# Self-attention logits on two strips of 64 array rows in a decoder-layer kernel

## The chip, the cores and the metric

The kernel runs on one core of a Trainium2 chip. The metric is the device time of one execution in microseconds (us), the median over several runs. A core has five engines that run side by side and meet at semaphores: TensorE (PE in the profile; PEld is its weight load), VectorE (DVE), ScalarE (ACT), GpSimd (POOL) and SyncE (SP, which here starts transfers).

## What is computed

One decoder layer on x of shape (32, 112, 256): self-attention with 16 heads of 16 dimensions, cross-attention to a context of 375 rows with 4 heads of 64 and a mask, and a feed-forward layer in which a router sends each token to one of 8 experts. Each part works on a layer-normed x and adds to it. The part that the change touches is

```python
q = (x @ Wq.T).reshape(N, S, H, hd).transpose(0, 2, 1, 3)
k = (x @ Wk.T).reshape(N, S, H, hd).transpose(0, 2, 1, 3)
v = (x @ Wv.T).reshape(N, S, H, hd).transpose(0, 2, 1, 3)
energy = jnp.einsum('nhqd,nhkd->nhqk', q, k)
attn = jax.nn.softmax(energy / jnp.sqrt(jnp.float32(hd)), axis=3)
out = jnp.einsum('nhql,nhld->nhqd', attn, v)
```

with N = 32 batches, S = 112 tokens, H = 16 and hd = 16.

## The kernel before

The kernel has two stages. The first is a loop over the 32 batches: both attentions and the router of a batch, after which its rows are scattered to memory by expert. The second runs 35 tiles of 128 sorted rows through the experts. The change lies in the first.

The loop is software-pipelined by hand. One round i works on several batches: N = i + 2 (first norm), S = i + 1 (self-attention's logits), C = i (self-attention's output, and the cross-attention's projections), L = i − 1 (the rest of the cross-attention), R = i − 2 and Q = i − 3 (router). Each engine has a function `iteration` that lists its steps in the order in which it issues them; semaphores carry the dependences, and there is no scheduler besides. Rounds 4 to 29 are a loop in hardware, those around them are written out with parts left off.

Self-attention's logits are made twice. Channels lie on the partitions: a chunk c holds 128 channels, that is 8 heads of 16 rows. To make the logits of a single head by a contraction over all 128 rows, VectorE writes an expanded q (`q_expand`, line 987): for each chunk eight copies of q's 112 columns, each multiplied by a 0/1 column of `head_of`, so that copy h keeps the rows of head h alone. Then, for each chunk:

- `self_max` (TensorE, line 474): eight bf16 matmuls, one for each head, on the upper halves of the fp32 words. The weights are one copy of q, the moving operand is k (112 columns). The outputs, 112 × 112 each, fill two PSUM banks of the pair U[c], four heads in each.
- VectorE takes the maxima of all eight heads (line 1013), and GpSimd writes their negatives on the diagonals of a bf16 matrix `neg_diag` (line 1312).
- `self_exp` (TensorE, lines 501 and 502): for each of the two banks an fp32 matmul of k (weights, 112 columns) with four copies of q (448 moving columns), and on top of it a bf16 matmul of ones with four diagonals, which takes the maxima off the logits. ScalarE then makes the exponentials from the pair (line 793), and later steps (`self_pv`, line 522) use them.

In TensorE's round the touched steps lie so: `x2_turn`, `self_max(S, 0)`, `q_proj(C)` (line 460), `self_max(S, 1)`, `pvx_turn`, `k_turn` (line 407, the helper of all transposes), `v(S)` (line 454), `q_turn`, `enc_turn`, `x3_turn` (407 again), `self_exp(S, 0)`, `out_proj(L)` (line 557), `router_red(R)` (line 572, with 16 weight columns), `self_exp(S, 1)`, `router_logits(R)` (line 577, with 16 rows), `cross_max(C, 0)` (line 492). `router_count` (lines 582 and 583) follows in the next round.

Of the kernel before, what the change touches and what calls it, by code (L numbers as in the profile page):

```python
# [24 lines left out]
ALU = mybir.AluOpType  # L25
# [3 lines left out]
P = 128  # L29
B, T, D = 32, 112, 256  # L30
S = 375
KT, KP = 3, 125
KC = D // P
H, HD = 16, 16
HC = P // HD
G, GD = 4, 64
E, F = 8, 1024
FC = F // P
# [16 lines left out]
def constants():  # L55

    half = GD // 2
    timescale = (np.float32(10000.0) ** (np.float32(2.0 / GD) * np.arange(half, dtype=np.float32))).astype(np.float32)
    def table(pos):
        rad = (pos.astype(np.float32)[:, None] / timescale[None, :]).astype(np.float32)  # L60
        s, c = np.sin(rad).astype(np.float32), np.cos(rad).astype(np.float32)
        return np.concatenate([c, c, -s, s], 1)
    ropeq = table(np.arange(S, S + T))
    ropek = table(np.arange(S)).reshape(KT, KP, 4 * half).transpose(1, 0, 2)
    p = np.arange(P)
    f = lambda a: np.ascontiguousarray(a, dtype=np.float32)
    misc = np.zeros((P, 8 + 8 + 28 + 8 + 36 + 36 + T), np.float32)
    misc[:, 0:8] = p[:, None] // HD == np.arange(HC)[None]
    misc[:, 8:16] = np.arange(E)[None] - E
    misc[:, 16:44] = P * np.arange(28)[None]  # L70
    misc[:, 44:52] = REGION * np.arange(E)[None]
    misc[:, 52:88] = np.arange(36)[None]
    misc[:, 88:124] = P * np.arange(36)[None]
    misc[:T, 124:124 + T] = (np.arange(T)[:, None] < np.arange(T)[None])

    token = np.concatenate([np.arange(B)[None] * T + p[:, None], B * T + p[:, None]], 1).astype(np.int32)
    pick = np.zeros((P, E, P), np.float32)
    for e in range(E):
        pick[3 * e:3 * e + 3, e] = 1.0
    return {"ropeq": f(ropeq), "ropek": f(ropek), "misc": f(misc), "pick": f(pick), "ident": f(np.eye(P)),  # L80
            "token": token}


def decoder(nc, a, out):
    with ExitStack() as ctx:
        def sb(name, shape, dt=F32):
            return ctx.enter_context(nc.sbuf_tensor(name, shape, dt))

        def psum(name, shape, dt=F32):
            return ctx.enter_context(nc.psum_tensor(name, shape, dt))  # L90
# [13 lines left out]
        x_over = (E * WE - EARLY - SELF) // D  # L104
        ident = sb("ident", [P, P])
        misc = sb("misc", [P, 124 + T])
        head_of = misc[:, 0:8]
        token = sb("token", [P, B + 1], I32)
        mean_rstd3 = sb("mean_rstd3", [T, B, 2])
        bias_rows = sb("bias_rows", [P, D], BF16)  # L110
# [3 lines left out]
        ones = sb("ones", [P, P], BF16)  # L114
# [25 lines left out]
        def carve(rows, shape, dt=F32):  # L140
            n = int(np.prod(shape))
            words = (n * (1 if dt == U8 else 2 if dt == BF16 else 4) + 3) // 4
            v = arena[0:rows, used[0]:used[0] + words]
            used[0] += words
            assert used[0] <= ARENA, used
            if dt != F32:
                v = v.bitcast(dt)[:, 0:n]
            names = "abc"[0:len(shape)]
            if len(shape) == 1:
                return v  # L150
            return v.rearrange("p (" + " ".join(names) + ") -> p " + " ".join(names),
                               **{k: s for k, s in zip(names, shape)})
# [9 lines left out]
        kT = carve(P, [KC, T])  # L162
# [38 lines left out]
        def over(rows, n):  # L201
            v = mem[0:rows, taken[0]:taken[0] + n]
            taken[0] += n
            assert taken[0] <= EARLY + SELF
            return v

        qexp = [over(P, HC * T).rearrange("p (h t) -> p h t", h=HC) for _ in range(KC)]
        prob = over(T, H * T).rearrange("p (h t) -> p h t", h=H)
        neg_diag = over(T, H * T // 2).bitcast(BF16).rearrange("p (h t) -> p h t", h=H)
        wqk, wv = (over(P, KC * n).rearrange("p (c n) -> p c n", c=KC) for n in (2 * D, D))  # L210
# [35 lines left out]
        U = [psum(f"pair{n}", [P, 2, NB]) for n in range(2)]  # L246
# [10 lines left out]
        qk_ps = b6[:, 0:4 * T].rearrange("p (k t) -> p k t", k=4)  # L257
# [146 lines left out]
        def _(pe):  # L404
# [58 lines left out]
            def top(ap):  # L463

                return ap.bitcast(BF16)[:, 1::2]

            def self_max(b, c):

                pe.wait_ge(Z["act_kT"], b + 1)
                pe.wait_ge(Z["dve_qexp"], KC * b + c + 1)  # L470
                if not isinstance(b, int) or b > 1:
                    pe.wait_ge(Z["act_xexp"], KT * (b - 1))
                for h in range(HC):
                    mm = pe.matmul(U[c][0:T, h // 4, (h % 4) * T:(h % 4 + 1) * T], top(qexp[c][:, h, :]),  # L474
                                   top(kT[:, c, :]), start=True, stop=True)
                mm.then_inc(Z["pe_smax"], 1)

            def q_turn(b):
# [17 lines left out]
            def self_exp(b, c):  # L496

                pe.wait_ge(Z["pool_D"], KC * b + c + 1)
                for n in range(2):
                    dst = U[c][0:T, n, 0:4 * T]  # L500
                    pe.matmul(dst, kT[:, c, :], qexp[c][:, 4 * n:4 * n + 4, :], start=True, stop=False)  # L501
                    mm = pe.matmul(dst, ones[0:T, 0:T],  # L502
                                   neg_diag[:, HC * c + 4 * n:HC * c + 4 * n + 4, :], start=False, stop=True)
                mm.then_inc(Z["pe_sexp"], 1)

# [8 lines left out]
            def self_pv(b, c):  # L514
# [5 lines left out]
                pe.wait_ge(Z["act_sexp"], KC * b + c + 1)  # L520
                for h in range(HC * c, HC * c + HC):
                    mm = pe.matmul(pvT_ps[:, h // PH, :], v1[:, h, :], prob[:, h, :],  # L522
# [66 lines left out]
            def iteration(i, N_on=True, S_on=True, C_on=True, L_on=True, R_on=True, Q_on=True):  # L589
# [23 lines left out]
                if S_on:  # L613
                    self_max(S, 0)
                if C_on:
                    q_proj(C)
                if S_on:
                    self_max(S, 1)
# [12 lines left out]
                if S_on:  # L631
                    self_exp(S, 0)
# [4 lines left out]
                if S_on:  # L637
                    self_exp(S, 1)
# [86 lines left out]
        def _(act):  # L725
# [64 lines left out]
            def self_exp(b, c):  # L790
                act.wait_ge(Z["pe_sexp"], KC * b + c + 1)
                act.wait_ge(Z["pe_pv"], b)
                act.activation(prob[:, HC * c:HC * c + HC, :].rearrange("p (a h) t -> p a (h t)", a=2),  # L793
                               U[c][0:T, :, 0:4 * T], ACT.Exp, scale=HD ** -0.5).then_inc(Z["act_sexp"], 1)
# [148 lines left out]
        def _(dve):  # L943
# [39 lines left out]
            def q_expand(b, c):  # L983

                dve.wait_ge(Z["act_kT"], b + 1)
                dve.wait_ge(Z["pe_sexp"], KC * b)
                dve.tensor_tensor(qexp[c], qk_ps[:, c, :].unsqueeze(1).to_broadcast([P, HC, T]),  # L987
                                  head_of.unsqueeze(2).to_broadcast([P, HC, T]), ALU.mult)\
                   .then_inc(Z["dve_qexp"], 1)

            def q_rope(b):
# [108 lines left out]
            def iteration(i, N_on=True, S_on=True, C_on=True, L_on=True, R_on=True, Q_on=True):  # L1100
# [10 lines left out]
                if S_on:  # L1111
                    q_expand(S, 0)
                if C_on:
                    apply2(C)
                if S_on:
                    q_expand(S, 1)
# [333 lines left out]
```

## Time and profile before

| | |
|---|---|
| median of 3 runs | 1069.91 us (1068.71 to 1071.03) |
| span of the profiled execution | 1070.0 us |
| TensorE, weight loads | busy 1004.2 us (94%), 779.2 us (73%) |
| VectorE, ScalarE, GpSimd | busy 548.0 (51%), 497.5 (47%), 286.4 us (27%) |
| self_exp's fp32 matmuls, line 501 | 256 records, busy 119.9 us |
| self_exp's bf16 matmuls, line 502 | 128 records, busy 45.2 us |
| self_max's matmuls, line 474 | 512 records, busy 38.1 us |
| q_expand, line 987 | 64 instructions, busy 69.5 us |

A record of a matmul lasts from its start to the end of the pipeline behind it, so records overlap, and the distance from one start to the next is what a matmul costs the stream. A mean of one instruction in a group is given in ns. The profile puts the idle time of an engine down to what ended it ("issue" where it shows no wait). A line of the timeline merges records of one group that follow each other: its first number is the start of the first, its second the time that they cover together.

### The profile page before, as it was taken

Reading aid. Unit: us, or ns where it says so; the run is one execution under the profiler, and the core shown is the slowest. Engines: PE = TensorE matmul, PEld = TensorE weight load, DVE = VectorE, ACT = ScalarE, POOL = GpSimd, SP = SyncE. Lnnn points to the kernel's source line nnn. Section 1 sums busy time; section 2 is a strip of 40 time slices with the busy share of each in tenths; the row PEclk is TensorE's granted clock in tenths of the full one; section 3 lists DMA queues with packets and bytes.
Section 4 is the critical chain, followed back from the end, with each engine's and each line's share of the span. In section 5 each row is a group of like instructions: output and inputs, shape, how many; then the busy total and the mean of one; then the engine's idle time right before and its main releaser. Section 6 shows DMA issues by size and latency. Waiting matters only on the chain.

```text
span 1070.0 us, 23425 instructions
## 1 busy us (share of the span) xinstructions
PE 1004.2 (94%) x6554; PEld 779.2 (73%) x6555; DVE 548.0 (51%) x1589; ACT 497.5 (47%) x1476; POOL 286.4 (27%) x466
## 2 busy tenths in 40 slices
PE   4899999999999999999999999998639999999994
PEld 3677677777677777677777777775239999999994
DVE  3567666667666766676766666665311111111110
ACT  1345544545544545544455544454114545554451
POOL 2223323323323323323233323222101122122121
PEclk9999999999999999999999999999559999999998
DMA  4222232222232222221111111143031111111110
GB/s 132 71 67 63 64 91 69 70 76 61 65 94 63 70 76 61 75 86 50 46 52 42 59 43 50 56 156 137 17 108 46 47 56 48 50 55 45 54 51 12
DMA packets 30489, 70.45 MB, mean 66 GB/s; under 512 B 4978, under 2 KB 13697, under 8 KB 30210
## 3 DMA queue, kind: packets, MB, share of 16 engines
q1 hardware_dynamic: 23874, 53.43, 16.5%
q0 software_dynamic: 6016, 15.68, 4.6%
q10 hardware_dynamic: 576, 1.05, 0.3%
q8 instruction: 12, 0.20, 0.1%
q14 instruction: 11, 0.09, 0.0%
HBM read 56.72 MB, written 14.32 MB: 66 GB/s over the span
## 4 chain that ended last, share of the span: by engine, by line
PE 91%; issue 1%; DVE 1%; DMA 1%; ACT 1%; SPq 1%; POOL 0%; POOLq 0%; ACTq 0%; DVEq 0%
PE pair L685 12%; PE bank L696 11%; PE pair L501 9%; PE bank L522 9%; PE pair L510 7%; PE bank L539 7%; PE bank L407 6%; PE bank L447 5%; PE bank L416 4%; PE bank L460 3%; PE bank L557 3%; PE bank L454 2%; PE pair L474 2%; PE pair L492 2%; PE pair L502 2%; PE pair L511 2%
## 5 line engine op out<-in xcount | busy, mean ns | idle before, releaser
L728 ACT ACTIVATE arena<-bank 128x224 f32<-128x224 f32 (+5 forms) x355 | 136.1, 404 | 316.6 <-PE bank L407 94.6
L685 PEld LDWEIGHTS pair<-arena 128*128 128x128 f32 x1120 | 134.7, 197 | 6.2 <-issue 4.5
L685 PE MATMUL pair<-arena 128*128 128x128 f32 x1120 | 135.1, 280 | 3.9 <-ACT arena L728 3.9
L696 PE MATMUL bank<-mem,arena 128*128 x560 | 126.8, 379 | 0.4 <-ACT arena L922 0.4
L1312 POOL TENSOR_SCALAR_AFFINE_SELECT mem<-arena 112x896 bf16<-112x896 f32 x64 | 64.7, 1011 | 221.9 <-DVE arena L1013 194.6
L501 PE MATMUL pair<-mem,arena 128*112 128x448 f32 x256 | 119.9, 549 | 0.0
L696 PEld LDWEIGHTS bank<-mem,arena 128*128 128x128 f32 x560 | 103.7, 190 | 13.6 <-issue 0.6
L522 PE MATMUL bank<-mem,arena 112*102 112x112 f32 x1024 | 110.3, 261 | 0.2 <-DVE arena L1176 0.2
L407 PE MATMUL bank<-ident,arena 112*128 112x112 f32 (+5 forms) x704 | 92.4, 254 | 16.3 <-DVE arena L954 12.0
L922 ACT ACTIVATE arena<-pair,arena 128x128 f32<-128x128 f32 x280 | 76.0, 384 | 60.3 <-PE bank L696 58.5
L522 PEld LDWEIGHTS bank<-mem,arena 112*102 112x102 f32 x1024 | 102.7, 168 | 0.5 <-DVE arena L1176 0.4
L407 PEld LDWEIGHTS bank<-ident,arena 112*128 112x128 f32 (+5 forms) x704 | 71.1, 130 | 42.8 <-issue 33.3
L510 PE MATMUL pair<-arena 65*125 65x448 f32 x192 | 91.9, 560 | 2.7 <-POOL neg_diagx L1321 2.7
L1386 POOL DMA_INDIRECT out_x<-out_row,out_token x35 | 34.7, 992 | 213.2 <-DVE out_token L1258 207.0
L1249 DVE COPY arena<-mem 128x1024 f32 x35 | 24.4, 696 | 120.5 <-PE pair L685 118.9
L1013 DVE TENSOR_REDUCE arena<-pair 112x8 f32<-112x896 f32 x64 | 69.4, 1086 | 28.8 <-PE pair L474 28.7
L793 ACT ACTIVATE mem<-pair 112x896 f32<-112x896 f32 x64 | 58.0, 907 | 56.1 <-PE pair L502 56.1
L539 PE MATMUL bank<-probx,arena 125*65 125x448 f32 x192 | 79.0, 547 | 0.6 <-ACT probx L805 0.6
L805 ACT ACTIVATE probx<-pair 125x448 f32<-125x448 f32 x96 | 52.2, 543 | 58.6 <-PE pair L511 58.6
L1257 DVE SCALAR_TENSOR_TENSOR out_row<-bank,arena 128x256 f32<-128x256 f32 x35 | 16.9, 484 | 115.2 <-PE bank L696 110.6
L987 DVE TENSOR_TENSOR mem<-bank,misc 128x896 f32<-128x896 f32 x64 | 69.5, 1088 | 0.1
L447 PE MATMUL bank<-arena,mem 128*128 128x112 f32 x512 | 64.2, 280 | 1.8 <-ACT arena L728 1.8
(141 smaller groups left out, 1576.6 us busy)
## 6 DMA issues: line engine op xcount, KB each, us to landing
arena<-in_ctx SPq DMA_DIRECT2D x32, 375.0 KB
ctxT<-in_ctxT SPq DMA_DIRECT2D x32, 375.0 KB, 3.0
mem<-in_w SPq DMA_DIRECT2D x20, 512.0 KB, 6.4
mem<-in_w SPq DMA_DIRECT2D x2, 3072.0 KB, 12.3
arena<-sorted_x POOLq DMA_DIRECT2D x35, 129.0 KB, 2.4
arena<-sorted_x SPq DMA_DIRECT2D x35, 128.0 KB, 2.1
mem<-in_x SPq DMA_DIRECT2D x32, 112.0 KB, 5.7
sorted_x<-pad SPq DMA_DIRECT2D x5, 257.0 KB, 3.8
```

The costliest lines, as they stand in the source:

```text
L407: return pe.transpose(dst, src, ident[0:rows, 0:rows])
L447: mm = pe.matmul(qk_ps[:, o, :], wqk[:, c, P * o:P * o + P], xnT[:, c, :], start=(c == 0), stop=(c == KC - 1))
L501: pe.matmul(dst, kT[:, c, :], qexp[c][:, 4 * n:4 * n + 4, :], start=True, stop=False)
L510: pe.matmul(dst, kxT[:, KP * t:KP * t + KP], qxT[:, :], start=True, stop=False)
L522: mm = pe.matmul(pvT_ps[:, h // PH, :], v1[:, h, :], prob[:, h, :], start=(h % PH == 0), stop=(h % PH == PH - 1 or h == H - 1))
L539: mm = pe.matmul(pvxT_ps, vx[:, t, :], probx[:, t, :], start=(t == 0), stop=(t == KT - 1))
L685: mm = pe.matmul(hT_ps[odd][:, k, :], w1_now[:, c, P * k:P * k + P], xsT[:, c, :], start=(c == 0), stop=(c == KC - 1))
L696: mm = pe.matmul(y_ps, hidT[:, k, :], w2[:, e, FC + k, :], start=False, stop=(k == FC - 1))
L728: return act.activation(dst, src, ACT.Copy)
L922: g = act.activation(hidT[:, k, :], hT_ps[odd][:, k, :], ACT.Gelu, bias=b1_now[:, k:k + 1])
L987: dve.tensor_tensor(qexp[c], qk_ps[:, c, :].unsqueeze(1).to_broadcast([P, HC, T]), head_of.unsqueeze(2).to_broadcast([P, HC, T]), ALU.mult)\
L1013: dve.tensor_reduce(nm[:, HC * c:HC * c + HC].rearrange("p (a h) -> p a h", a=2), U[c][0:T, :, 0:4 * T].rearrange("p a (h t) -> p a h t", ...
```

## The change

The expanded q has four copies instead of eight. `head_of` has four columns, and copy h keeps the rows of two heads: h in rows 0 to 63 and h + 4 in rows 64 to 127. A matmul on one half of the rows therefore sees a single head. `self_max` issues its eight matmuls on 64 rows each, alternating between the halves (the lower half writes the pair's first bank, the upper half its second). `self_exp` issues the two fp32 matmuls on 64 rows each, one behind the other, and then the two bf16 matmuls that take the maxima off; before, each bank had its fp32 and its bf16 matmul in turn. The outputs lie where they did.

```diff
+HQ = HC // 2
+ROWS = P // 2
...
-    misc[:, 0:8] = p[:, None] // HD == np.arange(HC)[None]
+    misc[:, 0:HQ] = p[:, None] // HD % HQ == np.arange(HQ)[None]
...
-        head_of = misc[:, 0:8]
+        head_of = misc[:, 0:HQ]
...
-        qexp = [over(P, HC * T).rearrange("p (h t) -> p h t", h=HC) for _ in range(KC)]
+        qexp = [over(P, HQ * T).rearrange("p (h t) -> p h t", h=HQ) for _ in range(KC)]
...
-                for h in range(HC):
-                    mm = pe.matmul(U[c][0:T, h // 4, (h % 4) * T:(h % 4 + 1) * T], top(qexp[c][:, h, :]),
-                                   top(kT[:, c, :]), start=True, stop=True)
+                for h in range(HQ):
+                    for n in range(2):
+                        rows = slice(ROWS * n, ROWS * n + ROWS)
+                        mm = pe.matmul(U[c][0:T, n, h * T:(h + 1) * T], top(qexp[c][rows, h, :]),
+                                       top(kT[rows, c, :]), start=True, stop=True)
                 mm.then_inc(Z["pe_smax"], 1)
...
                 for n in range(2):
-                    dst = U[c][0:T, n, 0:4 * T]
-                    pe.matmul(dst, kT[:, c, :], qexp[c][:, 4 * n:4 * n + 4, :], start=True, stop=False)
-                    mm = pe.matmul(dst, ones[0:T, 0:T],
+                    rows = slice(ROWS * n, ROWS * n + ROWS)
+                    pe.matmul(U[c][0:T, n, 0:4 * T], kT[rows, c, :], qexp[c][rows, :, :], start=True, stop=False)
+                for n in range(2):
+                    mm = pe.matmul(U[c][0:T, n, 0:4 * T], ones[0:T, 0:T],
                                    neg_diag[:, HC * c + 4 * n:HC * c + 4 * n + 4, :], start=False, stop=True)
                 mm.then_inc(Z["pe_sexp"], 1)
...
-                dve.tensor_tensor(qexp[c], qk_ps[:, c, :].unsqueeze(1).to_broadcast([P, HC, T]),
-                                  head_of.unsqueeze(2).to_broadcast([P, HC, T]), ALU.mult)\
+                dve.tensor_tensor(qexp[c], qk_ps[:, c, :].unsqueeze(1).to_broadcast([P, HQ, T]),
+                                  head_of.unsqueeze(2).to_broadcast([P, HQ, T]), ALU.mult)\
                    .then_inc(Z["dve_qexp"], 1)
```

## Rows read from the trace of the kernel before

**Rows 1.** The page, part 1: busy us, share of the span, instructions.
```profile
PE 1004.2 (94%) x6554; PEld 779.2 (73%) x6555; DVE 548.0 (51%) x1589; ACT 497.5 (47%) x1476; POOL 286.4 (27%) x466
```

**Rows 2.** The page, part 4: the chain that ended last, by engine.
```profile
PE 91%; issue 1%; DVE 1%; DMA 1%; ACT 1%; SPq 1%; POOL 0%; POOLq 0%; ACTq 0%; DVEq 0%
```

**Rows 3.** The page, part 2: TensorE's granted clock in tenths, 40 slices.
```profile
PEclk9999999999999999999999999999559999999998
```

**Rows 4.** Timeline of TensorE, one round earlier: start us, us covered, engine, line.
```profile
499.79 0.55 PE L492 MATMUL pair<-arena 65*112 65x375 bf16 x2
```

**Rows 5.** The same view: self_max's stretch of a round.
```profile
512.40 0.36 PE L407 MATMUL bank<-ident,arena 112*128 112x112 f32 x2
512.59 0.58 PE L474 MATMUL pair<-arena,mem 128*112 128x112 bf16 x8
513.20 1.12 PE L460 MATMUL bank<-wxq,arena 128*112 128x256 f32 x4
514.16 0.58 PE L474 MATMUL pair<-arena,mem 128*112 128x112 bf16 x8
514.58 0.71 PE L407 MATMUL bank<-ident,arena 65*112 65x65 f32 x7
```

**Rows 6.** The same view: from line 454 to self_exp of chunk 0.
```profile
515.13 1.03 PE L454 MATMUL bank<-mem,arena 128*112 128x256 f32 x4
516.00 1.02 PE L407 MATMUL bank<-ident,arena 112*64 112x112 f32 x8
516.86 0.92 PE L501 MATMUL pair<-mem,arena 128*112 128x448 f32 x2
517.62 0.35 PE L502 MATMUL pair<-mem,ones 112*112 112x448 bf16 x1
...
518.56 0.35 PE L502 MATMUL pair<-mem,ones 112*112 112x448 bf16 x1
518.75 1.03 PE L557 MATMUL bank<-wo,arena 128*112 128x256 f32 x4
```

**Rows 7.** The same view: line 572, self_exp of chunk 1, line 577 and behind.
```profile
519.71 0.56 PE L572 MATMUL bank<-arena 128*16 128x112 f32 x4
520.20 1.01 PE L501 MATMUL pair<-mem,arena 128*112 128x448 f32 x2
521.04 0.35 PE L502 MATMUL pair<-mem,ones 112*112 112x448 bf16 x1
...
521.99 0.35 PE L502 MATMUL pair<-mem,ones 112*112 112x448 bf16 x1
522.27 0.36 PE L577 MATMUL bank<-arena 16*112 16x8 f32 x2
522.56 0.55 PE L492 MATMUL pair<-arena 65*112 65x375 bf16 x2
522.95 0.35 PE L407 MATMUL bank<-ident,arena 112*128 112x112 f32 x2
...
524.67 0.50 PE L492 MATMUL pair<-arena 65*112 65x375 bf16 x2
525.01 0.17 PE L582 MATMUL bank<-onehot,tri 112*112 112x8 bf16 x1
```

**Rows 8.** q_expand's group (busy us, mean ns); line 474's waits for it (us, times).
```profile
L987 DVE TENSOR_TENSOR mem<-bank,misc 128x896 f32<-128x896 f32 x64 | 69.5, 1088 | 0.1
...
  DVE mem L987: 3.7, 1
```

**Rows 9.** Timeline of all engines, the same round; idle time and releaser in brackets.
```profile
513.20 0.70 PEld L460 LDWEIGHTS bank<-wxq,arena 128*112 128x112 f32 x4 [0.16 <-ACT arena L728]
...
515.84 0.42 DVE L1039 TENSOR_TENSOR arena<-bank,arena 112x256 f32<-112x256 f32 x1
...
517.39 1.03 POOL L1312 TENSOR_SCALAR_AFFINE_SELECT mem<-arena 112x896 bf16<-112x896 f32 x1 [1.96 <-DVE arena L1013]
...
522.38 0.92 ACT L793 ACTIVATE mem<-pair 112x896 f32<-112x896 f32 x1 [1.82 <-PE pair L502]
```

## Prediction

> **What bounds the kernel now.** I read the page's busy times first: TensorE is busy for 94% of the span [rows 1]; that alone proves little, since matmul records overlap in their pipeline. The chain of work that ended last settles it: 91% of the span is TensorE work, and every other engine has about 1% [rows 2]. So a nanosecond that leaves TensorE's stream is a nanosecond off the time, until another wait appears. The clock row is 9 in every slice of the attention stage, so TensorE runs at 2.4 GHz there [rows 3]. Then I read TensorE's timeline over one round of the loop. The rounds repeat with a period of 522.56 − 499.79 = 22.77 us [rows 4, 7], so one round speaks for all. What matters in it is the distance from the start of one group of records to the start of the next, not a record's own length, which contains the pipeline.
>
> The profiled span is 1070.0 us, the median of the timed runs 1069.91 us; I add my sum to the median as it is.
>
> **How a product shows.** Line 501 issues two products for each chunk, and each of them stands in the timeline as two records: an fp32 product is two weight loads with two matmuls. Such a product takes 517.62 − 516.86 = 0.76 us, 0.38 us for a record, and the bf16 product of line 502 behind it 518.75 − 518.56 = 0.19 us [rows 6]. Self_exp of one chunk is two of each, 1.89 us, and it lasts from 516.86 to 518.75 [rows 6]. Self_max of one chunk is eight bf16 records in 514.58 − 514.16 = 0.42 us [rows 5], 0.053 us each.
>
> **What a change of the array's shape costs.** The new matmuls use 64 rows, their neighbours more than 64, so TensorE has to change over. The trace has two neighbours of unusual shape, with 16 weight columns (line 572) and 16 rows (line 577), and both cost something at each end. Ahead of line 572 the four records of line 557 take 519.71 − 518.75 = 0.96 us, where the four of the same size on line 454 take 516.00 − 515.13 = 0.87 [rows 6, 7]: 0.09 us is lost. Ahead of line 577 one record of line 502 takes 522.27 − 521.99 = 0.28 instead of 0.19 us: 0.09 again [rows 7]. Behind line 572 its four records take 0.49 us where two of the same number of columns take 0.19 (512.40 to 512.59): 0.10 lost, and the next fp32 product takes 0.84 instead of 0.76 us, since its first weights are no longer loaded under the matmul ahead: 0.08 to 0.09 [rows 5, 7]. Behind line 577 the bf16 pair of line 492 takes 522.95 − 522.56 = 0.39 us instead of 525.01 − 524.67 = 0.34: a bf16 load exposed is 0.05 [rows 7]. So a change of shape costs 0.09 us, plus 0.09 for an exposed fp32 load or 0.05 for a bf16 one. No row shows 64 rows. The bound below is zero: the 64-column transposes that open the eight of line 407 follow line 454 with nothing lost (its four records take 0.87 us, 0.22 each, where line 557's took 0.09 more) [rows 6, 7]. I take 0.09, since a change in the number of rows is what line 577 shows.
>
> **What the strips give.** No row shows two matmuls on different rows at once. For the four fp32 records of a chunk, X, the bounds are 1.51 us (one behind the other, as now) and 0.76 us (the strips wholly side by side). Between them: the records in the trace start in the order of the program, and in that order come both records of strip 0 and then both of strip 1. The second record of strip 0 has to wait for the first, which holds the same rows, and so the first record of strip 1 starts only beside the second of strip 0. Three records' time remains instead of four: 3 × 0.38 = 1.13 us, or 1.22 if strip 1's first load (0.09) is not done ahead. I take the middle, 1.17. For self_max's eight records the weights alternate with the matmuls, and a load takes about as long as its matmul (0.05 each); I bound it by 0.42 us (no gain) and 0.25 us (pairs abreast, with the loads between).
>
> The Trainium skill, "TensorE: Matmul & The Clock Gate", Part 3, says that matmuls start and end strictly in program order, while those on different row groups run at once. The order of starts agrees with the trace; the running at once is shown by no row here. By that rule the three-record time would hold.
>
> **The sum, one round.**
> Self_max, chunk 0: now 513.20 − 512.59 = 0.61 us, of which 0.42 is work and the rest is TensorE's wait for ScalarE's copy ahead of line 460 (0.16 us shown) [rows 5, 9]. New: 0.09 + 0.05 to enter, 0.25 to 0.42, 0.09 to leave, 0.48 to 0.65 us; below 0.61 the wait remains. So 0 to +0.04; I take +0.02.
> Self_max, chunk 1: now 0.42. New: 0.14 + (0.25 to 0.42) + 0.09 + 0.05, that is +0.11 to +0.28. A part goes into existing slack: the eight transposes of line 407 take 516.86 − 516.00 = 0.86 us where 8 × 0.097 = 0.78 would do, as their middle waits for VectorE's line 1039, which ends at 516.26 [rows 6, 9]. That leaves +0.03 to +0.20; I take +0.10.
> Self_exp, chunk 0: now 1.89. New: enter 0.09 + 0.09, X, leave 0.09 + 0.05, then two bf16 products 0.38: 0.70 + X = 1.83 to 1.92, −0.06 to +0.03; I take −0.02.
> Self_exp, chunk 1: now 522.18 − 520.20 = 1.98 us, with the change of shape behind line 572 already in it. New: 0.09 + X + 0.14 + 0.38 = 1.74 to 1.83: −0.24 to −0.15; I take −0.19.
> Together −0.09 us a round, between −0.27 and +0.12. Times 32 batches: −2.9 us, between −8.6 and +3.8.
>
> **VectorE.** q_expand halves from 896 to 448 elements, at most 0.54 of its 1.09 us [rows 8]. In the loop this buys nothing: the records of line 474 waited for it only once in the whole run, for 3.7 us [rows 8]; I take that to be the first round, which has no other batch's work to hide it. There both chunks' expansions stand in series ahead of the maxima: at most 1.1 us, and with a fixed part in each I take 0.9 us, once.
>
> **Nothing else becomes late.** The two bf16 products that now follow both strips leave the signal to ScalarE at the end of the last, as now; no wait is added on any queue. GpSimd's diagonal for chunk 1 is done at 517.39 + 1.03 = 518.42, 1.8 us ahead of its product; ScalarE's exponential of chunk 1 ends at 523.30, 1.4 us before line 492 needs its pair [rows 7, 9]. A round shorter by a tenth uses up none of it.
>
> Forecast: 1069.91 − 2.9 − 0.9 = 1066.1 us; its own range is −9.7 to +3.3, 1060 to 1073 us.
>
> **The rivals.** (1) The strips run wholly side by side, X = 0.76. Self_exp then costs 1.46 and 1.37 us, −0.43 and −0.61; with self_max at its low end (0 and +0.03) a round gains 1.0 us: −32 − 0.9, 1037 us. Against it: no record in the trace starts ahead of its predecessor. The Trainium skill, "TensorEngine Tiling (Array Packing)", Theoretical Speedup, gives up to 2× for a contraction of 64 or less; by that rule this rival would come about, and no row here shows it.
> (2) Entering 64 rows costs nothing, as with the 64-column transposes, and the three-record time holds. Self_exp is 0.28 to 0.38 us shorter in each chunk, self_max 0 to 0.17 in chunk 1: about −0.75 a round, −24 − 0.9, 1045 us (1038 to 1051). Against it stand lines 572 and 577, with 0.09 us at each of their ends. The Trainium skill, the same page, Key Properties, says that changing the tiling mode drains TensorE; by that rule this rival is out, and the trace agrees for 16 rows and 16 columns, not for 64 columns.
> (3) Slower: the strips don't overlap, X = 1.51, so the change doesn't do what it says and only its changes of shape remain. Self_exp costs 2.21 and 2.12, +0.32 and +0.14; self_max +0.04 and +0.20; +0.70 a round, +22 − 0.9, 1091 us. The point at which the sign turns is X = 1.22: with the middle values for self_max the round changes by 0.12 + 0.70 + 0.61 − 1.89 − 1.98 + 2X. For it speaks that the trace has never two records side by side beyond their pipeline; against it that the two strips share neither rows nor PSUM banks.
>
> **How the numbers follow.** Chances: forecast 0.58, (1) 0.13, (2) 0.10, (3) 0.16, something unforeseen 0.03. About 0.2% (2.1 us) is what a measurement tells from no change. Within the forecast's own range (1060 to 1073) I give 0.60 to faster by more than that, 0.27 to the same, 0.13 to slower. Faster: 0.35 + 0.13 + 0.10 + 0.01 = 0.59; same 0.16 + 0.01 = 0.17; slower 0.07 + 0.16 + 0.01 = 0.24. The range leaves out (3) and the unforeseen and reaches from (1) to the forecast's upper end: 1036 to 1074.
>
> **What would show it.** Right: line 501's four records take 1.13 to 1.22 us from the first start to the end of the last, and the next record of line 502 starts 0.14 us later; line 474's records in chunk 1 begin 0.09 us later behind line 460. X near 0.76 shows (1), 1.51 shows (3), and line 502 starting at once behind line 501 shows (2). The prediction is wrong too if TensorE's granted clock falls below its present row in the loop, or if a round shows a new wait of more than 0.1 us.

## The result, and the profile after

The changed kernel takes 1037.85 us (1037.37 to 1038.49, four runs); the kernel before took 1070.47 us in the runs beside it. The ratio is 0.9697, with a 95% interval of 0.9682 to 0.9713: 32 us or 3.0% faster. The forecast was 1066.1 us, 4 us faster. The direction was right and the size was not, by a factor of eight; the time is the one that rival (1) gave, 1037 us.

The profiled execution has a span of 1036.6 us, 33.4 less than before. TensorE is as busy as it was in share, and still the chain (page of the changed kernel: parts 1, 2 and 4, and from part 5 the group of self_exp's fp32 matmuls with its busy us and mean ns):

```profile
PE 970.9 (94%) x6554; PEld 740.1 (71%) x6555; DVE 516.4 (50%) x1589; ACT 494.0 (48%) x1476; POOL 286.4 (28%) x466
PEclk9999999999999999999999999998569999999998
PE 90%; ACT 2%; issue 1%; DMA 1%; DVE 1%; SPq 1%; POOL 0%; POOLq 0%; ACTq 0%; DVEq 0%
L505 PE MATMUL pair<-mem,arena 64*112 64x448 f32 x256 | 65.4, 588 | 0.0
```

The share [rows 1] shows nothing of the gain, the group does: the same 256 records cover 65.4 us instead of 119.9. The clock row is 9 throughout the loop, as before [rows 3]. Where the time went stands in TensorE's timeline of one round. The columns are start, us covered, engine, line; lines moved down by two to five, so 478 is self_max, 505 and 507 are self_exp's fp32 and bf16 matmuls, 462 is q_proj, 409 the transposes, 562 out_proj, 582 router_logits, 496 cross_max.

```profile
498.12 0.55 PE L496 MATMUL pair<-arena 65*112 65x375 bf16 x2
...
510.74 0.36 PE L409 MATMUL bank<-ident,arena 112*128 112x112 f32 x2
...
511.54 1.12 PE L462 MATMUL bank<-wxq,arena 128*112 128x256 f32 x4
512.59 0.42 PE L478 MATMUL pair<-arena,mem 64*112 64x112 bf16 x8
512.94 0.76 PE L409 MATMUL bank<-ident,arena 65*112 65x65 f32 x7
513.54 1.03 PE L456 MATMUL bank<-mem,arena 128*112 128x256 f32 x4
514.40 0.93 PE L409 MATMUL bank<-ident,arena 112*64 112x112 f32 x8
515.27 1.01 PE L505 MATMUL pair<-mem,arena 64*112 64x448 f32 x4
516.21 0.59 PE L507 MATMUL pair<-mem,ones 112*112 112x448 bf16 x2
516.63 1.03 PE L562 MATMUL bank<-wo,arena 128*112 128x256 f32 x4
...
518.08 1.01 PE L505 MATMUL pair<-mem,arena 64*112 64x448 f32 x4
...
519.53 0.36 PE L582 MATMUL bank<-arena 16*112 16x8 f32 x2
519.82 0.38 PE L496 MATMUL pair<-arena 65*112 65x375 bf16 x1
```

A round is now 519.82 − 498.12 = 21.70 us instead of 22.77: 1.07 us less. From the fourth self_exp to the last there are 28 such rounds; they take 688.81 − 81.40 = 607.4 us where they took 721.75 − 84.31 = 637.4, which is 30.0 of the 33.4 us. About 2 us of the rest lie ahead of the first self_exp (20.83 us against 22.84, though a second profile of the changed kernel has 21.50), 0.9 in the three rounds behind it and 0.4 at the end. Within the round:

| stretch, start to start | before | after | change |
|---|---|---|---|
| transposes ahead of self_max 0, and it, up to q_proj | 513.20 − 512.40 = 0.80 [rows 5] | 511.54 − 510.74 = 0.80 | 0.00 |
| q_proj, self_max 1, seven transposes, up to v | 515.13 − 513.20 = 1.93 [rows 5, 6] | 513.54 − 511.54 = 2.00 | +0.07 |
| eight transposes ahead of self_exp 0 | 0.86 [rows 6] | 515.27 − 514.40 = 0.87 | +0.01 |
| self_exp 0, up to out_proj | 1.89 [rows 6] | 516.63 − 515.27 = 1.36 | −0.53 |
| self_exp 1, up to router_logits | 522.27 − 520.20 = 2.07 [rows 7] | 519.53 − 518.08 = 1.45 | −0.62 |

All of the gain is self_exp's. Its four fp32 records with their entry and exit take 516.21 − 515.27 = 0.94 us. With 0.09 for the exposed first load and 0.09 for the change of shape behind them, X is 0.76 us: the time of two records, where 1.17 was forecast. So the question of the experiments is why the strips overlap from the first record on, and what each half of the change brings.

### The profile page after: what moved, and what is told of

Same layout as the page of the kernel before. It is cut to its first block, busy times and chain, and to the rows that moved or that the text cites. A ratio compares the mean times of both kernels' runs of the same rounds, so it can differ in the third digit from the quotient of the medians.

```text
span 1036.6 us, 23425 instructions
## 1 busy us (share of the span) xinstructions
PE 970.9 (94%) x6554; PEld 740.1 (71%) x6555; DVE 516.4 (50%) x1589; ACT 494.0 (48%) x1476; POOL 286.4 (28%) x466
## 4 chain that ended last, share of the span: by engine, by line
PE 90%; ACT 2%; issue 1%; DMA 1%; DVE 1%; SPq 1%; POOL 0%; POOLq 0%; ACTq 0%; DVEq 0%
PE pair L690 13%; PE bank L701 11%; PE bank L527 9%; PE pair L515 7%; PE bank L544 7%; PE bank L409 6%; PE pair L505 5%; PE bank L449 5%; PE bank L418 4%; PE bank L462 3%; PE pair L507 3%; PE bank L562 3%; PE bank L456 3%; PE pair L496 2%; PE pair L516 2%; ACT arena L733 2%
## 5 line engine op out<-in xcount | busy, mean ns | idle before, releaser
L505 PE MATMUL pair<-mem,arena 64*112 64x448 f32 x256 | 65.4, 588 | 0.0
L449 PEld LDWEIGHTS bank<-arena,mem 128*128 128x128 f32 x512 | 61.3, 196 | 2.1 <-ACT arena L733 2.1
```

The source lines that it names most:

```text
L449: mm = pe.matmul(qk_ps[:, o, :], wqk[:, c, P * o:P * o + P], xnT[:, c, :], start=(c == 0), stop=(c == KC - 1))
L505: pe.matmul(U[c][0:T, n, 0:4 * T], kT[rows, c, :], qexp[c][rows, :, :], start=True, stop=False)
```

## The experiments

Theory S: each strip has an order of its own, so a record of the upper strip passes those of the lower that wait. Theory P, on which the forecast stood: records start in the program's order over the whole array.

**The strips on lines of their own.** The edit writes the two strips on separate lines, so that the trace tells them apart (477 and 504 lower, 479 and 505 upper), and lets self_max issue the lower strip's four matmuls ahead of the upper's.

```diff
-                for h in range(HQ):
-                    for n in range(2):
-                        rows = slice(ROWS * n, ROWS * n + ROWS)
-                        mm = pe.matmul(U[c][0:T, n, h * T:(h + 1) * T], top(qexp[c][rows, h, :]),
-                                       top(kT[rows, c, :]), start=True, stop=True)
+                for h in range(HQ):
+                    pe.matmul(U[c][0:T, 0, ...], top(qexp[c][low, h, :]), ...)
+                for h in range(HQ):
+                    mm = pe.matmul(U[c][0:T, 1, ...], top(qexp[c][high, h, :]), ...)
...
+                pe.matmul(U[c][0:T, 0, 0:4 * T], kT[low, c, :], qexp[c][low, :, :], ...)
+                pe.matmul(U[c][0:T, 1, 0:4 * T], kT[high, c, :], qexp[c][high, :, :], ...)
```

> The changed kernel, with the matmuls of the two strips written on lines of their own, and self_max issuing all four matmuls of the lower strip ahead of the four of the upper one (before: alternating). Theory S (each strip keeps an order of its own, and a matmul waits only for its own strip): the starts of the two lines alternate in the timeline although the program has one strip first, self_max takes as long as in the changed kernel (0.35 us to line 409's first start in chunk 1), and the time stays at 1037 to 1039 us. Theory P (starts follow the program's order, and what looks like overlap from the first record on is owed to the way the two halves of an fp32 product were laid out): all four of the lower strip start first and only the last stands beside the upper strip's first, 7 slots of 0.053 us instead of 4: about 0.15 us more for each chunk, partly hidden in chunk 0, +5 to +9 us.

Measured: 1038.46 us (ratio 0.9694, 0.9669 to 0.9719), the changed kernel's time. TensorE's timeline of this kernel, self_max of chunk 1 and self_exp of chunk 0:

```profile
513.54 0.26 PE L477 MATMUL pair<-arena,mem 64*112 64x112 bf16 x1
513.55 0.26 PE L479 MATMUL pair<-arena,mem 64*112 64x112 bf16 x1
513.64 0.21 PE L477 MATMUL pair<-arena,mem 64*112 64x112 bf16 x1
513.65 0.21 PE L479 MATMUL pair<-arena,mem 64*112 64x112 bf16 x1
513.69 0.21 PE L477 MATMUL pair<-arena,mem 64*112 64x112 bf16 x1
513.71 0.21 PE L479 MATMUL pair<-arena,mem 64*112 64x112 bf16 x1
513.75 0.21 PE L477 MATMUL pair<-arena,mem 64*112 64x112 bf16 x1
...
513.90 0.76 PE L409 MATMUL bank<-ident,arena 65*112 65x65 f32 x7
...
516.22 0.63 PE L504 MATMUL pair<-mem,arena 64*112 64x448 f32 x1
516.23 0.63 PE L505 MATMUL pair<-mem,arena 64*112 64x448 f32 x1
516.69 0.54 PE L504 MATMUL pair<-mem,arena 64*112 64x448 f32 x1
516.70 0.54 PE L505 MATMUL pair<-mem,arena 64*112 64x448 f32 x1
```

The program has all of line 477 ahead of all of line 479; the trace has them alternating, 0.01 us apart. The upper strip's first matmul passes three matmuls of the lower strip, and their weight loads, that stand ahead of it in the program. The fp32 halves do the same: line 505's first record starts 0.01 us behind line 504's first, not 0.47 us later beside its second. It was not the compiler that put them so: in the compiled program of this kernel TensorE's instructions have the source's order, four loads with their matmuls of the lower strip and then four of the upper, and low, low, high, high for the fp32 records. Theory P falls for records of different strips, S holds. The Trainium skill, "TensorE: Matmul & The Clock Gate", Part 3, says that matmuls start and end strictly in program order; the trace here does not agree, 516.23 against 516.69, and the measurement decides.

**Both products on one strip.** Is it the second strip, or that 64 rows are quicker than 128? The edit puts both fp32 products on the lower strip.

```diff
                 for n in range(2):
-                    rows = slice(ROWS * n, ROWS * n + ROWS)
+                    rows = slice(0, ROWS)
                     pe.matmul(U[c][0:T, n, 0:4 * T], kT[rows, c, :], qexp[c][rows, :, :], start=True, stop=False)
```

> The changed kernel, with both fp32 products of self_exp on the lower 64 rows (so the upper bank gets the logits of the wrong heads; the work's size is the same). Theory S (the gain is that two strips run side by side): the four records stand one behind the other again, 1.49 instead of 0.75 us, +0.75 us for each chunk, +1.5 us a round, about 1085 us: slower than the kernel before, since the changes of shape (0.3 us for each chunk) remain. Rival H (64 rows are streamed faster than 128, whichever rows they are): no change, 1038 us.

Measured: 1089.80 us (ratio 1.0179, 1.0147 to 1.0212). Its timeline at self_exp of chunk 1, in two rounds:

```profile
487.65 1.75 PE L505 MATMUL pair<-mem,arena 64*112 64x448 f32 x4
...
510.83 1.75 PE L505 MATMUL pair<-mem,arena 64*112 64x448 f32 x4
512.51 0.59 PE L507 MATMUL pair<-mem,ones 112*112 112x448 bf16 x2
```

The four records now take 512.51 − 510.83 = 1.68 us against 0.94: without the 0.18 us of entry and exit X is 1.50, one record behind the other. Half the rows are no quicker; the whole gain is the second strip's. The 0.74 us of each chunk are 47 us in 32 batches. About 5 us more were measured, and 4.3 of them lie in the first round: from the first self_exp to the second it is 46.85 − 21.13 = 25.72 us against 40.78 − 20.83 = 19.95 in the changed kernel, 5.8 us more instead of 1.5. There the fp32 records of both chunks last twice as long as in the loop (four cover 3.33 us instead of 1.75); in the changed kernel only the first chunk's do (1.84 us, then 1.01).

It is also rival (3) played out, whose price was 1091 us. That the time comes so near is partly luck: a round costs 510.83 − 487.65 = 23.18 us, 0.41 more than before and not 0.70, which is 12 us in 28 rounds; the longer first round brings 6 (25.72 against 42.38 − 22.84 = 19.54).

**One half of the change at a time.** With eight copies kept, each strip can take the four copies of its own heads, and each step can be moved to strips alone.

Self_exp alone (the two bf16 matmuls follow, as in the change):

```diff
+                    pe.matmul(U[c][0:T, n, 0:4 * T], kT[rows, c, :], qexp[c][rows, 4 * n:4 * n + 4, :], ...)
...
```

Self_max alone:

```diff
+                        mm = pe.matmul(U[c][0:T, n, h * T:(h + 1) * T], top(qexp[c][rows, 4 * n + h, :]),
+                                       top(kT[rows, c, :]), start=True, stop=True)
```

> The kernel before, with only self_exp on strips: q keeps eight copies, and each strip takes the four of its own heads; self_max is on all 128 rows as before. Theory S with 0.09 us for each change of shape: self_exp gains 0.53 us in chunk 0 and 0.62 in chunk 1, 1.15 us a round, and self_max's own loss in the changed kernel (about 0.07 us a round in chunk 1) is gone; 1070.5 - 35 = 1035 us (1033.5 to 1037), 1 to 4 us faster than the changed kernel, though the first round gets its longer expansion back (1 to 1.5 us). Rival (self_max's strips bring a share of the gain): slower than the changed kernel, 1040 us or more.

> The kernel before, with only self_max on strips, from eight copies of q; self_exp on all 128 rows. Theory S: self_max's records are halved in time, 0.42 to about 0.21 us, but entering costs 0.09 + 0.05 and leaving 0.09 + 0.05 to 0.09; chunk 0 hides it behind line 460's wait for ScalarE, chunk 1 loses about 0.07 us: +2 us, 1071.5 to 1073. Rival (self_max gains on strips): 0.1 us or more a round gained, 1067 or less.

Measured: self_exp alone 1038.22 us (0.9696, 0.9674 to 0.9718); self_max alone 1069.90 us (0.9999, 0.9984 to 1.0014). Self_exp alone brings it all; both expectations for self_max's part, a loss of 2 us for S and a gain for its rival, missed. So did the 1033.5 to 1037 us expected of self_exp alone, which had that loss taken off. TensorE's timelines, of self_exp alone and then of self_max alone, with two starts of the same line a round apart and the transposes ahead of self_exp of chunk 0:

```profile
509.66 2.42 PE L541 MATMUL bank<-probx,arena 125*65 125x448 f32 x6
...
515.51 1.02 PE L408 MATMUL bank<-ident,arena 112*64 112x112 f32 x8
516.47 1.01 PE L502 MATMUL pair<-mem,arena 64*112 64x448 f32 x4
...
531.37 2.42 PE L541 MATMUL bank<-probx,arena 125*65 125x448 f32 x6
```

```profile
509.70 2.42 PE L542 MATMUL bank<-probx,arena 125*65 125x448 f32 x6
...
515.63 0.93 PE L408 MATMUL bank<-ident,arena 112*64 112x112 f32 x8
516.39 0.92 PE L504 MATMUL pair<-mem,arena 128*112 128x448 f32 x2
...
532.45 2.42 PE L542 MATMUL bank<-probx,arena 125*65 125x448 f32 x6
```

Rounds of 21.71 and 22.75 us. The eight transposes explain it. Their work is about 0.77 us. Before they took 0.86 [rows 6], with 0.09 of waiting for VectorE in them. With self_max alone they take 516.39 − 515.63 = 0.76: self_max of chunk 1 is 0.07 us longer, TensorE comes later, and the wait is gone. With self_exp alone they take 0.96: the wait is there and 0.09 for the change of shape comes on top. In the changed kernel the one fills the other, 0.87. So self_max on strips costs nothing here, and on its own brings nothing.

**A matmul of another shape between the strips.** This takes back the other part of the edit, the order of self_exp's four matmuls.

```diff
                 for n in range(2):
                     rows = slice(ROWS * n, ROWS * n + ROWS)
                     pe.matmul(U[c][0:T, n, 0:4 * T], kT[rows, c, :], qexp[c][rows, :, :], start=True, stop=False)
-                for n in range(2):
                     mm = pe.matmul(U[c][0:T, n, 0:4 * T], ones[0:T, 0:T],
```

> The changed kernel with self_exp's matmuls in the order of the kernel before: for each bank its fp32 matmul on 64 rows and then its bf16 matmul on 112 rows. Theory S with 0.09 us for a change of shape: a matmul of another shape between the strips keeps them apart, so nothing overlaps, and each chunk changes shape four times instead of twice: 0.09 + 0.75 + 0.09 + 0.05 + 0.19 for a bank, twice, and 0.09 in between, about 2.4 us against 1.36: +1.0 us for each chunk, +2.0 us a round, about 1102 us. Rival: the strips overlap across the bf16 matmul, which costs only its changes of shape: +0.2 us for each chunk, about 1050 us.

Measured: 1108.09 us (ratio 1.0355, 1.0320 to 1.0390), 3.5% slower than the kernel before. Its timeline at self_exp of chunk 0:

```profile
519.25 1.00 PE L505 MATMUL pair<-mem,arena 64*112 64x448 f32 x2
520.18 0.40 PE L506 MATMUL pair<-mem,ones 112*112 112x448 bf16 x1
520.51 1.00 PE L505 MATMUL pair<-mem,arena 64*112 64x448 f32 x2
521.44 0.40 PE L506 MATMUL pair<-mem,ones 112*112 112x448 bf16 x1
521.67 0.60 PE L561 MATMUL bank<-wo,arena 128*112 128x256 f32 x2
```

Each product takes 0.93 us, of which 0.75 is work, and each bf16 matmul 0.33 or 0.23 where 0.19 is work: 521.67 − 519.25 = 2.42 us for the chunk, as S expected, against 1.36 with the strips side by side: 1.06 us for each chunk, about 68 of the 70 us between this kernel and the changed one. The time is 6 us over the expected 1102: here too the first round is longer by more than a later one (46.03 − 20.80 = 25.23 us). The upper strip passes the lower strip's records, but not a bf16 matmul between them. That matmul changes the shape, and on its 112 rows it also holds most of the upper strip's; no run tells which of the two keeps the strips apart.

With the kernel that has both products on one strip, this gives the price of entry and exit without the rows of before: four records there take 1.68 us and two here 0.93, so two records are 0.75 and entry and exit together 0.18.

**What is late next: self_max joined.** Self_max of chunk 1 moves ahead of q_proj, which saves an entry and an exit.

```diff
                     self_max(S, 0)
+                    self_max(S, 1)
                 if C_on:
                     q_proj(C)
-                if S_on:
-                    self_max(S, 1)
```

> The changed kernel with self_max of chunk 1 right behind that of chunk 0, ahead of q_proj: one entry and one exit less for each round. If TensorE's stream alone counts, 0.4 us a round goes, 1025 us. But VectorE's chain from the end of q_proj to the step ahead of enc_turn takes 2 us, and self_max of chunk 1 had filled 0.35 us of it: then TensorE waits there (at q_turn and enc_turn) and only 0.05 to 0.2 us a round is left, 1032 to 1036 us. I expect the second.

Measured: 1037.03 us (0.9696, 0.9674 to 0.9718), no gain, not even the small one expected. From its timelines of TensorE and VectorE, q_proj and the end of the stretch behind it:

```profile
511.57 1.12 PE L462 MATMUL bank<-wxq,arena 128*112 128x256 f32 x4
...
513.22 1.03 PE L456 MATMUL bank<-mem,arena 128*112 128x256 f32 x4
...
514.13 0.42 DVE L1043 TENSOR_TENSOR arena<-bank,arena 112x256 f32<-112x256 f32 x1
514.15 1.17 PE L409 MATMUL bank<-ident,arena 112*64 112x112 f32 x8
515.25 1.01 PE L505 MATMUL pair<-mem,arena 64*112 64x448 f32 x4
```

From q_proj's start to self_exp it is 515.25 − 511.57 = 3.68 us, against 515.27 − 511.54 = 3.73 in the changed kernel, though a self_max of 0.35 us has left the stretch. Line 456 takes 0.93 instead of 0.86 us and the eight transposes 1.10 instead of 0.87: 0.30 us of new waiting. What they wait for would be VectorE's chain from q_proj to enc_turn: its last step (line 1043) ends at 514.55, in the middle of the eight transposes, and the weight load of enc_turn's first one starts at 514.67. To test that, the next kernel, on top of the joined self_max, puts the two transposes that don't need VectorE's new result ahead of the two that do; a control does it to the changed kernel alone, and the changed kernel runs again beside them.

```diff
-                if L_on:
-                    enc_turn(L)
                 if R_on:
                     x3_turn(R, C_on)
+                if L_on:
+                    enc_turn(L)
```

> The kernel with joined self_max, and x3_turn ahead of enc_turn. If what ate the joined self_max's gain is VectorE's chain behind q_proj (theory V), then two transposes that don't wait for VectorE fill 0.19 us of the 0.24 us by which the eight transposes of line 409 are stretched: 0.15 to 0.2 us a round less, 21.5 us a round, 1030 to 1033 us, faster than the changed kernel by 5 to 7 us. If ScalarE or another engine was what bound the round (rival), the wait moves and the round stays at 21.7 us.

> The changed kernel with x3_turn ahead of enc_turn and nothing else. In the changed kernel the eight transposes take 0.86 us, 0.77 of work and 0.09 for the change of shape behind them, so nothing waits there; the swap gives 0 (theory V): 21.69 us a round, the time of the changed kernel within 1.5 us. Rival (the order of the two transposes matters by itself): 0.1 us or more a round.

> The changed kernel on the same chip as the two above: 0.970 of the kernel before, 21.69 us a round.

Measured: 1031.10 us (0.9640, 0.9617 to 0.9663) for the joined and swapped kernel, 1037.84 us (0.9698, 0.9672 to 0.9725) for the control, 1036.53 us (0.9695, 0.9674 to 0.9716) for the changed kernel. The timeline of the joined and swapped kernel:

```profile
503.96 2.42 PE L544 MATMUL bank<-probx,arena 125*65 125x448 f32 x6
...
509.65 0.94 PE L409 MATMUL bank<-ident,arena 112*64 112x112 f32 x8
510.52 1.01 PE L505 MATMUL pair<-mem,arena 64*112 64x448 f32 x4
...
525.42 0.92 PE L544 MATMUL bank<-probx,arena 125*65 125x448 f32 x2
```

The transposes are back at 510.52 − 509.65 = 0.87 us and the round is at 21.46; line 456 starts at 508.71, so its longer time stays (0.94). So what the transposes had waited for was VectorE's chain. The swap pays only together with the joined self_max, and the two are 5 us faster than the changed kernel and 38 faster than the one before.

**Self_exp joined as well.** On top of the joined self_max (without the swap), the fp32 strips of both chunks stand one behind the other. Self_exp is here the fp32 part alone, which waits for VectorE's maxima, and self_less the bf16 part, which waits for GpSimd's diagonals.

```diff
+                    self_exp(S, 0)
+                    self_exp(S, 1)
+                    self_less(S, 0)
                 if L_on:
                     out_proj(L)
                 if R_on:
                     router_red(R)
                 if S_on:
-                    self_exp(S, 1)
+                    self_less(S, 1)
```

> As the kernel with joined self_max, and the fp32 strips of both chunks of self_exp one behind the other (those of chunk 1 wait for VectorE's maxima, and the bf16 matmuls alone for GpSimd's diagonals); chunk 1's bf16 matmuls stay behind router_red. One change of shape less for each round: 0.14 to 0.18 us, 1027 to 1031 us if nothing else gets late; if the maxima of chunk 1 are not ready (they end 0.3 to 0.5 us ahead by the changed kernel's timeline), the gain goes into that wait and the time equals that of the joined self_max.

Measured: 1035.26 us (0.9678, 0.9657 to 0.9700), not to be told from the joined self_max. From its TensorE timeline, and from the view of line 530 the waits ahead of it (us, times):

```profile
515.48 1.76 PE L505 MATMUL pair<-mem,arena 64*112 64x448 f32 x8
517.17 0.59 PE L510 MATMUL pair<-mem,ones 112*112 112x448 bf16 x2
...
520.24 0.36 PE L409 MATMUL bank<-ident,arena 112*128 112x112 f32 x2
520.59 1.77 PE L530 MATMUL bank<-mem,arena 112*102 112x112 f32 x16
...
  issue: 2.5, 14
  ACT mem L802: 2.3, 11
```

The fp32 strips of both chunks take 517.17 − 515.48 = 1.69 us against twice 0.94, which is the change of shape saved. But a wait comes in at the start of the next round, ahead of self_pv (line 530): the two transposes there take 0.35 us where two cost 0.19. The profile puts this wait down to ScalarE's exponential in 11 rounds and to nothing that it shows in 14. Those are 25, as many as the hardware loop over rounds 4 to 29 has turns, and the timeline has the wait at each turn and at no other start of a round but the first, which waits for VectorE: the rounds into and out of the loop take 21.51 us, the ones between them 21.71 to 21.76. ScalarE's exponential of the chunk that self_pv needs first had ended at 518.7. So the wait belongs to the loop's turn and not to ScalarE; what is late there was not tried.

## Why the prediction was wrong, point by point

- **What bounds the kernel**: right. TensorE's stream set the time, and 28 rounds times 1.07 us are 30 of the 33.4 us.
- **The step that failed: X**, the time of the four fp32 records, "three records' time remains instead of four", 1.17 us as the middle of 1.13 and 1.22. It is 0.76. The text took the order of starts in the trace as a rule of the whole array. But in the trace of before every record holds rows that its neighbour holds too, so a record could not have passed another, whatever the rule: the rows didn't bear on the question. The two strips on lines of their own show that the order holds for a strip. The error is 0.41 us for each chunk, 26 us in 32 batches, which is nearly all of the 28 us between forecast and result.
- **The cost of a change of shape**: right, and it held for 64 rows. 0.09 us and an exposed load stand behind the fp32 records (0.94 = 0.09 + 0.76 + 0.09) and ahead of the bf16 ones (516.63 − 516.21 = 0.42 = 0.05 + 0.38). The two experiments that keep the strips from overlapping give the same 0.18 us on their own. Rival (2), no cost at 64 rows, falls.
- **Self_max, chunk 0**, forecast 0 to +0.04: 0.00. **Chunk 1**, +0.11 to +0.28 ahead of the slack, and +0.10 behind it: +0.07, and all of it goes into the slack at line 409, as self_max alone shows. The records' own time came in at the low end: 0.35 us to the next group, of which 0.14 is exit and its load.
- **Self_exp**: −0.53 and −0.62 us, where rival (1) had −0.43 and −0.61; the entry's 0.09 lies in the stretch ahead of it, in place of the wait that was there.
- **VectorE**: right. The expansion takes 0.62 us instead of 1.09, the loop gains nothing from it (self_exp alone, with eight copies, has the same round), and the one wait of the first round falls from 3.7 us [rows 8] to 2.1 in one profile of the changed kernel and 2.8 in the other, by 0.9 to 1.6 us where 0.9 was forecast.
- **Rival (1)** had 0.13, against it "no record in the trace starts ahead of its predecessor", the same reading that failed. Its X of 0.76 is what was measured, and it gave the time.
- **Rival (3)** had X right for two products on one strip (1.50 us), but 0.70 us a round was too much (0.41), and its total came near partly by luck. It is not what the chip does with two strips.
- **"Nothing else becomes late"**: right for this change, by little. VectorE's chain behind q_proj has hardly any slack left: the joined self_max took 0.35 us out of that stretch and lost 0.30 of it to waiting, 0.23 of which the swap gave back.

## What to carry to other kernels

Here matmuls that contract over 64 rows ran in pairs when they sat on different halves of the rows and wrote different banks (fewer rows, or one bank for both, were not tried); each half-array product cost as much as a full one, so all the gain was in issuing the halves next to each other, with no other matmul between them. Count the changes of shape (here 0.09 us and an exposed weight load for each side of a group): a group of four fp32 records of 0.38 us wins half a microsecond, one of eight bf16 records of 0.05 us only breaks even, and a bf16 matmul left between the strips turned 3% faster into 3.5% slower. An order read off a trace is a rule only where the trace has a case that could have broken it.

## What the runs showed of the hardware that was not expected

- TensorE kept an order for each strip of 64 rows: a matmul of the upper 64 rows started 0.01 us behind the lower strip's first, past three matmuls of the lower strip that the program has ahead of it (513.55 against 513.64, 513.69 and 513.75). So these two strips needed no interleaving by hand; both orders of self_max's matmuls took the same time.
- The weight loads of two strips ran side by side too: the first load of either strip starts at 516.22 and 516.23, and both strips' second fp32 records start 0.47 us behind their first (516.69 − 516.22, and 516.70 − 516.23), which is one load of 0.09 and one record of 0.38, not two loads.
- Two strips side by side lost next to nothing to each other: X was 0.76 us against 0.75 for one product alone, in the kernel with a bf16 matmul between the strips.
